# Two small loads moved ahead of the weights, 44 identity transposes ahead of the first product, and a weight split moved from before the first graph into graphs 1 and 2

## The chip, the cores and the metric

The kernel runs on one core of a Trainium2 chip. Its time is device time of one execution in microseconds (us); lower is better. A core has a matrix engine (TensorE, PE in the profile), a vector engine (VectorE, DVE), an activation engine (ScalarE, ACT), a general engine (GpSimd, POOL) and an engine that here only issues transfers (SyncE, SP). PEld is TensorE's load of stationary operands.

## What is computed

Two graph-attention layers with residual and layer norm over 32 graphs of 256 nodes with 256 features, all in float32:

```python
# layer 0: 8 heads of 64; layer 1: 4 heads of 64, no input norm
h = (x - mu) * rsqrt(var + eps) * gamma + beta
q, k, v = split(h @ w_qkv.T)
scores = where(adj | eye, q k^T * 64**-0.5, -1e9)
out0 = softmax(scores) v @ w_out.T + b_out
x = layernorm(x + out0)
# layer 1 the same with Wq, Wk, Wv, Wo, bo and mask adj
x = layernorm(x + out1)
```

The kernel gets float32 accuracy from float16 products: each operand is split into a high and a low float16 part (`*_hi`, `*_lo`), and a product is three products of parts.

## The kernel before, in words

A graph has 256 nodes, in two tiles of 128 rows. The program works through 64 graph steps (32 graphs of layer 0, then 32 of layer 1), and every engine has its own hand-written program over the same sequence of **iterations** `j` from -3 to 66. Iteration `j` does the attention of graph `j`, pair of heads by pair of heads (`p` = 0 to 3 in layer 0), and beside it the projections of graph `j + 1`, the input of graph `j + 2` and the output of graphs `j - 1` and `j - 2`. The first and last few iterations of a layer are written out, the others run in a loop. Semaphores alone tie the engines together; what one engine does is in the fixed order of its own program.

The first graph comes in like this. SP loads its input `x_in` (`load_input`), then the query and key weights of layer 0 into a staging area inside `mid` (L553), then `gamma_b` and `beta_b`, each one row of 256 numbers written to all 128 partitions (L557), then the second input, and then the value and output weights, the biases and the weights of layer 1. DVE and POOL make the statistics, ACT writes `normed` (L741), POOL multiplies by gamma into `scaled` (L610, it waits for both loads of gamma and beta) and adds beta into `h_in` (L615). ACT then writes the high part `h_split` (L755) and POOL the low part (L623), SP transposes both by DMA into `hT` (L471), and TensorE projects queries and keys (`queries_keys`, `split_product` L1054), one piece of 128 channels of each at a time, into two PSUM banks `work_ps` in turn. ACT takes the high part of each piece (L731) and DVE the low part (L908), which frees the bank.

The weights are split too, in eight **pieces**, each with one ACT instruction (L834) and one DVE instruction (L958) in `split_weights(it, p)`. The table `split_after` says at which iteration and pair: the four query/key pieces at (-2, 2), in ACT's order ahead of the high part of the first `h_split`; the values and the output weights of layer 0 at (-2, 3); and the two pieces of layer 1 (1536 and 512 columns) at (-1, 3), that is while graph 0 is being projected. The weights of layer 1 are read first by graph 32. The staging area is graphs 20 to 31 of `mid`, so `store` waits with graph 0's output until all pieces are split.

In the attention of a pair DVE masks the scores (`mask_pair`, L988), ACT exponentiates (L796), TensorE transposes the even head (L1143) into `probT_ps`, a DMA transposes the odd one, and TensorE multiplies by the values into `value_ps`, which DVE normalises into `attn` (L1012).

Of the kernel before, what the change touches and what calls it, by code (L numbers as in the profile page):

```python
# [32 lines left out]
P = 128  # L33
# [9 lines left out]
DMA = 16  # L43
# [6 lines left out]
ALL = 2 * GRAPHS  # L50
FIRST_J, LAST_J = -3, ALL + 2
PEEL = 4
POOL_ODD = ((1, 3), (0,))

# [37 lines left out]
def iteration_of(j):  # L93
    return Iteration(j // 2, j % 2)
# [78 lines left out]
def finished_graph(it):  # L173

    if it.layer is LAYER0:
        return Graph(it, -2)
    return None if it.fixed and it.j == GRAPHS else Graph(it, -3)
# [32 lines left out]
def due(count):  # L210

    return not isinstance(count, int) or count > 0

def over_graphs(eng, iteration):

    for j in range(FIRST_J, PEEL):
        iteration(iteration_of(j))
    for layer in LAYERS:  # L220
        last = layer.first + GRAPHS
        with eng.Fori((layer.first + PEEL) // 2, (last - PEEL) // 2) as i:
            iteration(Iteration(i, 0, layer))
            iteration(Iteration(i, 1, layer))
        for j in range(last - PEEL, min(last + PEEL - 1, LAST_J) + 1):
            iteration(iteration_of(j))

def build(nc, x, adj, gamma, beta, wqkv0, wo0, bo0, wq1, wk1, wv1, wo1, bo1, out):
    with ExitStack() as ctx:  # L230
        def sb(name, shape, dtype=F32):
            return ctx.enter_context(nc.sbuf_tensor(name, shape, dtype))

        def psum(name):
            return ctx.enter_context(nc.psum_tensor(name, [P, 512], F32))

        def sem(name):
            return ctx.enter_context(nc.semaphore(name))
# [3 lines left out]
        probT_ps, value_ps = psum("probT_ps"), psum("value_ps")  # L242
# [3 lines left out]
        ident = sb("ident", [P, P])  # L246
# [3 lines left out]
        gamma_b = sb("gamma_b", [P, EMB])  # L250
        beta_b = sb("beta_b", [P, EMB])
# [68 lines left out]
        x_normed, x_scaled, h_ready = sem("x_normed"), sem("x_scaled"), sem("h_ready")  # L320
# [23 lines left out]
        affine_loaded, biases_loaded = sem("affine_loaded"), sem("biases_loaded")  # L344
        weights_hi, weights_lo = sem("weights_hi"), sem("weights_lo")
# [15 lines left out]
        def of_role(array, ly, k):  # L361

            return array[:, :, 0:2 * ly.inner].rearrange("p c (r k n) -> p c r k n", k=2, n=P)[:, :, :, k, :]

        def of_pair(array, p):
            return array[:, :, 2 * P * p:2 * P * (p + 1)]

        def of_values(array, ly):
# [3 lines left out]
        pieces = [(qk_weights_loaded, 2 * ET * DMA, of_pair(stage0, p), of_pair(w0.w_hi, p), of_pair(w0.w_lo, p))  # L372
                  for p in range(LAYER0.pairs)]
# [5 lines left out]
        V_PIECE, OUT_PIECE = LAYER0.pairs, LAYER0.pairs + 1  # L379

        split_after = {(-2, 2): pieces[:V_PIECE], (-2, 3): pieces[V_PIECE:OUT_PIECE + 1],
                       (-1, 3): pieces[OUT_PIECE + 1:]}

        def pieces_after(it, p):
            return split_after.get((it.j, p), []) if it.fixed else []
# [1 line left out]
        def nodes_of(array, g):  # L387

            return array[bass.ds(g.index, 1)].rearrange("g (t p) c -> p (g t) c", p=P)

        def mid_of(g):
            return mid[:, bass.ds(g.index, 1)].rearrange("p g t e -> p (g t) e")
# [29 lines left out]
        def _(sp):  # L422
            by_row = "(c p) n -> p c n"

            def load_input(g):

                if not g.live:
                    return
                if g.layer is LAYER0:
                    if due(g.n - 1):  # L430
                        sp.wait_ge(x_normed, g.n - 1)
                    src = nodes_of(x, g)
                else:
                    if g.after(-2).layer is LAYER1:
                        sp.wait_ge(h_lo_done, g.n - 1)
                    else:
                        sp.wait_ge(x_normed, g.n - 1)
                    if g.it.fixed and g.index < GRAPHS:
                        sp.wait_ge(stored[g.par], DMA * (g.index // 2 + 1))
                    src = mid_of(g)  # L440
                sp.dma_start(x_in[g.par][:, :, :], src).then_inc(x_loaded[g.par], DMA)
# [61 lines left out]
            def store(g):  # L503

                if g is None or not g.live:
                    return
                if g.is_number(0):
                    sp.wait_ge(weights_lo, len(pieces))
                sp.wait_ge(finished, g.n + 1)
                dst = mid_of(g) if g.layer is LAYER0 else nodes_of(out, g)  # L510
                sp.dma_start(dst, y_out[g.par][:, :, :]).then_inc(stored[g.par], DMA)

            def iteration(it):

                for p in range(it.layer.pairs):
# [14 lines left out]
                    else:  # L530
# [7 lines left out]
                        if p == 1:  # L538
# [4 lines left out]
                            store(finished_graph(it))  # L543
                if it.fixed and it.j == GRAPHS + PEEL - 1:
                    for b in range(2):
                        sp.wait_ge(stored[b], DMA * GRAPHS // 2)

            load_input(Graph(iteration_of(0), 0))
            for k in range(2):  # L550
                rows = wqkv0[:, k * LAYER0.inner:(k + 1) * LAYER0.inner]
                for e in range(ET):
                    sp.dma_start(of_role(stage0, LAYER0, k)[:, e],  # L553
                                 rows[e * P:(e + 1) * P].rearrange("p (r n) -> p r n", n=P)).then_inc(
                                     qk_weights_loaded, DMA)
            for tile, row in ((gamma_b, gamma), (beta_b, beta)):
                sp.dma_start(tile[:, :], row.partition_broadcast(P)).then_inc(affine_loaded, DMA)  # L557
            load_input(Graph(iteration_of(0), 1))
            sp.dma_start(of_values(stage0, LAYER0), wqkv0[:, 2 * LAYER0.inner:].rearrange(by_row, p=P)).then_inc(
                v_weights_loaded, DMA)  # L560
# [15 lines left out]
        def _(pool):  # L576
# [66 lines left out]
            def odd_low(g, p):  # L643

                if not g.live or p not in POOL_ODD[g.layer.index]:
                    return
# [240 lines left out]
        def _(dve):  # L887
# [66 lines left out]
            def split_weights(it, p):  # L954
                for _, _, stage, hi, lo in pieces_after(it, p):

                    dve.wait_ge(weights_hi, [piece[2] is stage for piece in pieces].index(True) + 1)
                    nc.vector.scalar_tensor_tensor(out=lo, in0=stage, scalar=WSCALE, in1=hi,  # L958
                                                   op0=ALU.mult, op1=ALU.subtract).then_inc(weights_lo, 1)
# [9 lines left out]
            def odd_low(g, p):  # L969

                if not g.live or p in POOL_ODD[g.layer.index]:
                    return
# [76 lines left out]
        def _(pe):  # L1049
# [31 lines left out]
            def output_product(c, begin):  # L1081

                g = c.graph
                for half in range(2 - g.layer.index):
                    pe.wait_ge(attnT_loaded[g.half_buffer(half)], DMA * (g.half_turn() + 1))
                ly, w = c.graph.layer, weights[c.graph.layer.index]
                begun = any(kind == OUT_BEGIN for _, kind, _, _ in c.graph.it.plan())
                for t in range(NT):
                    if begun and begin != (t == 0):
                        continue  # L1090
                    m = split_product(work_ps[c.bank][:, t * EMB:(t + 1) * EMB],
                                      [(attn_block(c.graph, t, 0, p), attn_block(c.graph, t, 1, p),
                                        w.wo_hi[:, p, :], w.wo_lo[:, p, :]) for p in range(ly.pairs)])
                return m
# [79 lines left out]
            def works(it, slot):  # L1174
                for c, begin in chunks_and_begins(it, slot):
                    work(c, begin)

            def iteration(it):
                for p in range(it.layer.pairs):
# [3 lines left out]
                    works(it, 2 * p)  # L1183
                    works(it, 2 * p + 1)

            pe.wait_ge(constants, 6)
            over_graphs(pe, iteration)

# [20 lines left out]
```

## Time and profile before

| | us |
|---|---|
| median of 3 runs | 992.01 (989.24 to 992.61) |
| the profiled execution, its own time | 993.56 |
| its span, first to last instruction | 991.8 |
| TensorE busy | 920.2 (93%) |
| VectorE busy | 873.5 (88%) |
| ScalarE busy | 842.5 (85%) |
| GpSimd busy | 730.2 (74%) |

A busy TensorE is the time in which a matmul was in flight, from its issue to its modelled end, and not TensorE at its peak. Some 2 us of the execution's time lie outside the span.

### The profile page before, as it was taken

What the parts mean: (1) busy time and instruction counts of PE and PEld (TensorE: products, weight loads), DVE (VectorE), ACT (ScalarE), POOL (GpSimd) and SP (SyncE); (2) the same over time, 40 slices, a digit from 0 to 9 for tenths busy, and PEclk for the clock granted to TensorE, in tenths of its full rate; (3) what the DMA queues carried; (4) which work ended last, traced back from release to release, by engine and by line L of the source; (5) the groups of instructions that cost most, each with busy time, mean ns of one, the idle gap of its engine ahead of it and who ended that gap; (6) DMA issues with size and microseconds to landing.
All of it is one profiled execution on the core that took longest, in us unless ns stands there. A gap on an engine that the chain in (4) does not pass through costs nothing. (4 is left out here: it accounts for less than half of the span.)

```text
span 991.8 us, 36863 instructions
## 1 busy us (share of the span) xinstructions
PE 920.2 (93%) x11904; PEld 715.7 (72%) x11904; DVE 873.5 (88%) x2952; ACT 842.5 (85%) x1801; POOL 730.2 (74%) x875
## 2 busy tenths in 40 slices
PE   1899999999999999999999999999999999999983
PEld 1567767776777677767776777778788888888762
DVE  2889989898899899989998999888999999999984
ACT  3788888888888888888888889888889999999873
POOL 4567777777777777877777777577788788787754
PEclk9999999999999999999999999999999999999997
DMA  7367766656665666566656667889888888888884
GB/s 196 68 123 145 130 139 136 143 125 138 138 141 124 140 137 143 122 141 139 141 122 140 140 144 134 144 168 170 184 204 196 200 199 195 203 192 202 181 159 111
DMA packets 434230, 151.22 MB, mean 152 GB/s; under 512 B 392448, under 2 KB 421632, under 8 KB 434176
## 3 DMA queue, kind: packets, MB, share of 16 engines
q1 hardware_dynamic: 434176, 150.53, 71.3%
q8 instruction: 30, 0.49, 0.2%
q14 instruction: 24, 0.20, 0.1%
HBM read 24.64 MB, written 8.39 MB: 33 GB/s over the span
## 5 line engine op out<-in xcount | busy, mean ns | idle before, releaser
L988 DVE CUSTOM_DVE_ANT_0 score_ps<-score_ps,mask 128x256 f32<-128x256 f32 x768 | 302.8, 456 | 61.2 <-PE score_ps L1128 55.2
L796 ACT ACTIVATE prob<-score_ps,low_max 128x256 f32<-128x256 f32 x768 | 309.5, 471 | 24.8 <-DVE low_max L988 24.2
L1054 PE MATMUL work_ps<-hT,w_hi 128*128 128x256 f16 x1536 | 260.9, 274 | 22.0 <-DMA hT<-h_split 21.8
L1054 PE MATMUL work_ps<-hT,w_lo 128*128 128x256 f16 x768 | 210.4, 274 | 0.0
L648 POOL TENSOR_TENSOR prob_split<-prob,prob_split 128x512 f16<-128x512 f32 x96 | 111.1, 1158 | 100.0 <-ACT prob_split L784 100.0
L775 ACT ACTIVATE probT_hi<-probT_ps 128x512 f16<-128x512 f32 x192 | 114.6, 597 | 78.3 <-PE probT_ps L1143 73.4
L1054 PEld LDWEIGHTS work_ps<-hT,w_hi 128*128 128x128 f16 x1536 | 140.9, 98 | 41.9 <-issue 21.8
L1054 PE MATMUL work_ps<-w_hi,hT 128*128 128x512 f16 (+1 forms) x512 | 134.1, 326 | 21.6 <-DVE qk_lo L908 21.6
L1054 PE MATMUL work_ps<-wo_hi,attnT 128*128 128x256 f16 x768 | 142.3, 274 | 9.3 <-DMA attnT<-attn_split 7.2
L908 DVE SCALAR_TENSOR_TENSOR qk_lo<-work_ps,qk_hi 128x512 f16<-128x512 f32 x192 | 130.9, 682 | 13.8 <-ACT qk_hi L731 13.7
L1143 PE MATMUL probT_ps<-ident,prob 128*128 128x128 f32 x768 | 125.8, 286 | 3.4 <-DVE probT_lo L966 3.1
L632 POOL TENSOR_TENSOR attn_split<-attn,attn_split 128x512 f16<-128x512 f32 x96 | 122.9, 1281 | 7.7 <-ACT attn_split L766 7.5
L966 DVE TENSOR_TENSOR probT_lo<-probT_ps,probT_hi 128x512 f16<-128x512 f32 x192 | 127.7, 665 | 0.0
L659 POOL TENSOR_SCALAR mask<-adj_in 128x512 f32<-128x512 uint8 x64 | 123.5, 1929 | 0.0
L784 ACT ACTIVATE prob_split<-prob 128x512 f16<-128x512 f32 x192 | 122.0, 635 | 1.1
L731 ACT ACTIVATE qk_hi<-work_ps 128x512 f16<-128x512 f32 x192 | 115.5, 602 | 5.4 <-PE work_ps L1054 2.8
L1143 PEld LDWEIGHTS probT_ps<-ident,prob 128*128 128x128 f32 x768 | 80.5, 140 | 43.9 <-issue 42.1
L988 DVE DVE_READ_ACCUMULATOR2_ANT low_max<- 128x1 f32 x768 | 108.1, 141 | 0.0
L1128 PE MATMUL score_ps<-qk_hi 64*128 64x256 f16 x768 | 106.5, 274 | 0.0
L1054 PE MATMUL work_ps<-wo_lo,attnT 128*128 128x256 f16 x384 | 105.2, 274 | 0.0
L1128 PE MATMUL score_ps<-qk_hi,qk_lo 64*128 64x256 f16 x768 | 104.6, 269 | 0.0
L1128 PE MATMUL score_ps<-qk_lo,qk_hi 64*128 64x256 f16 x768 | 104.6, 269 | 0.0
(65 smaller groups left out, 2480.0 us busy)
## 6 DMA issues: line engine op xcount, KB each, us to landing
x_in<-in_x SPq DMA_DIRECT2D x32, 256.0 KB, 2.9
x_res<-in_x SPq DMA_DIRECT2D x32, 256.0 KB, 2.8
mid<-y_out SPq DMA_DIRECT2D x32, 256.0 KB, 2.5
x_in<-mid SPq DMA_DIRECT2D x32, 256.0 KB, 2.5
x_res<-mid SPq DMA_DIRECT2D x32, 256.0 KB, 2.5
out<-y_out SPq DMA_DIRECT2D x32, 256.0 KB, 2.6
adj_in<-in_adj SPq DMA_DIRECT2D x64, 64.0 KB, 2.2
oddT<-prob_split SPq DMA_TRANSPOSE x192, 3.3
```

The source lines that it names most:

```text
L632: nc.gpsimd.tensor_tensor(attn_split[b][:, :, 1, :], attn[b][:, :, :], attn_split[b][:, :, 0, :], ALU.subtract).then_inc(attn_lo_done, 1)
L659: nc.gpsimd.tensor_scalar(mask[g.par][:, :, :], adj_in[g.par][:, :, :], BIG, BIG, ALU.mult, ALU.subtract).then_inc(mask_raw if g.layer is ...
L731: e = nc.scalar.activation(qk_hi[:, qk_place(g, c.index), :], ps[:, :], ACT.Copy, scale=1 / WSCALE)
L775: nc.scalar.activation(probT_hi[p % 2][:, :, :], in_two(probT_ps), ACT.Copy).then_inc(probT_hi_done, 1)
L784: nc.scalar.activation(prob_split[p % 2][:, 0], prob[p % 2][1][:, :, :], ACT.Copy).then_inc(odd_hi_done, 1)
L796: e = nc.scalar.activation(prob[p % 2][b][:, qt, :], score_ps[p % 2][b][:, qt * NODES:(qt + 1) * NODES], ACT.Exp, bias=low_max[:, p % 2, b ...
L908: e = nc.vector.scalar_tensor_tensor(out=qk_lo[:, qk_place(g, c.index), :], in0=ps[:, :], scalar=1 / WSCALE, in1=qk_hi[:, qk_place(g, c.in ...
L966: nc.vector.tensor_tensor(probT_lo[p % 2][:, :, :], in_two(probT_ps), probT_hi[p % 2][:, :, :], ALU.subtract).then_inc(probT_lo_done, 1)
L988: e = nc.vector.tensor_tensor_reduce(sc, sc, mask[g.par][:, qt, :], -SCALE, BIG, ALU.add, ALU.min, low_max[:, p % 2, b, qt:qt + 1])
L1054: m = nc.tensor.matmul(dst, a, b, start=n == 0, stop=n == len(mms) - 1)
L1128: m = nc.tensor.matmul(score_ps[p % 2][b][:, qt * NODES:(qt + 1) * NODES], q[rows, at, qt * P:(qt + 1) * P], k[rows, at, NODES:], start=n ...
L1143: m = nc.tensor.transpose(probT_ps[:, at:at + P], prob[p % 2][0][:, qt, kt * P:(kt + 1) * P], ident[:, :])
```

## The change

Three edits. SP issues the loads of gamma and beta directly behind the first input, ahead of the four loads of query and key weights. TensorE, before its first projection, waits until `scaled` of graph 0 is written (`x_scaled`) and transposes the 128x128 float32 identity 44 times into `probT_ps`, whose content nobody reads. And the two split pieces of layer 1 move from iteration -1, pair 3, to iteration 1, pair 1 (the 1536 columns) and iteration 2, pair 1 (the 512 columns); `store` then waits with graph 0 for the pieces of layer 0 alone and with graph 3 for all.

```diff
+WARM_UP = 44
...
         split_after = {(-2, 2): pieces[:V_PIECE], (-2, 3): pieces[V_PIECE:OUT_PIECE + 1],
-                       (-1, 3): pieces[OUT_PIECE + 1:]}
+                       (1, 1): pieces[OUT_PIECE + 1:OUT_PIECE + 2], (2, 1): pieces[OUT_PIECE + 2:]}
...
                 if g.is_number(0):
+                    sp.wait_ge(weights_lo, OUT_PIECE + 1)
+                if g.is_number(PEEL - 1):
                     sp.wait_ge(weights_lo, len(pieces))
...
             load_input(Graph(iteration_of(0), 0))
+            for tile, row in ((gamma_b, gamma), (beta_b, beta)):
+                sp.dma_start(tile[:, :], row.partition_broadcast(P)).then_inc(affine_loaded, DMA)
             for k in range(2):
...
-            for tile, row in ((gamma_b, gamma), (beta_b, beta)):
-                sp.dma_start(tile[:, :], row.partition_broadcast(P)).then_inc(affine_loaded, DMA)
             load_input(Graph(iteration_of(0), 1))
...
+            def warm_up():
+
+                pe.wait_ge(x_scaled, 1)
+                for _ in range(WARM_UP):
+                    nc.tensor.transpose(probT_ps[:, 0:P], ident[:, :], ident[:, :])
+
             pe.wait_ge(constants, 6)
+            warm_up()
             over_graphs(pe, iteration)
```

On ScalarE, around the projection of graph 0, the program before has (`w_hi` and `wo_hi` are the split pieces, `qk_hi` and `v_hi` the high parts of the projections, `prob` the first exponentials):

```order
7 L741 ACTIVATE normed<-x_in,x_stats_nmr,x_stats_rstd 128x256 x2
8 L755 ACTIVATE h_split<-h_in 128x2x2x128
9 L731 ACTIVATE qk_hi<-work_ps 128x512 x2
10 L834 ACTIVATE w_hi<-mid 128x1536
11 L834 ACTIVATE wo_hi<-mid 128x512
12 L731 ACTIVATE qk_hi<-work_ps 128x512 x2
13 L735 ACTIVATE v_hi<-work_ps 128x8x64
14 L796 ACTIVATE prob<-score_ps,low_max 128x256 x4
```

After the change the same place reads:

```order
7 L744 ACTIVATE normed<-x_in,x_stats_nmr,x_stats_rstd 128x256 x2
8 L758 ACTIVATE h_split<-h_in 128x2x2x128
9 L734 ACTIVATE qk_hi<-work_ps 128x512 x4
10 L738 ACTIVATE v_hi<-work_ps 128x8x64
11 L799 ACTIVATE prob<-score_ps,low_max 128x256 x4
```

The two split pieces no longer stand between the second and the third piece of queries and keys; VectorE's program loses its two instructions between the third and the fourth `qk_lo` in the same way.

On VectorE, in iteration 1 behind the low part of pair 0's even head, the changed program has the new place of the larger piece:

```order
83 L969 TENSOR_TENSOR probT_lo<-probT_ps,probT_hi 128x512
84 L961 SCALAR_TENSOR_TENSOR w_lo<-mid,w_hi 128x1536
85 L1015 TENSOR_TENSOR attn<-value_ps,inv_sum 128x2x128
86 L991 ISA score_ps,low_max<-score_ps,mask 128x256
87 L991 ISA low_max 128x1
```

Before, `attn` and the mask of pair 2 followed `probT_lo` directly. On ScalarE the matching `w_hi` now stands ahead of `normed` and of pair 0's `probT_hi` in that iteration.

## Rows read from the trace of the kernel before

**Rows 1.** The page: the span of the profiled execution.

```profile
span 991.8 us, 36863 instructions
```

**Rows 2.** Busy time by stretch: us, busy of each engine (x instructions), clock, DMA.

```profile
150.00:250.00 100.00, 96.24 (x1230) 73.05 (x1230) 90.10 (x308) 87.56 (x188) 74.87 (x92) 1.00 0.64 137
```

**Rows 3.** Waits from 60 to 120 us: us in total, times, longest.

```profile
PE work_ps L1054 <- DVE qk_lo L908: 2.4, 3, 1.1
```

**Rows 4.** Timeline from the start: start, duration, engine, line, operation, [idle before <- releaser].

```profile
6.62 1.09 ACT L741 ACTIVATE normed<-x_in,x_stats_nmr,x_stats_rstd 128x256 f32<-128x256 f32 x2 [4.53 <-POOL x_stats_nmr L599]
8.06 2.19 ACT L834 ACTIVATE w_hi<-mid 128x512 f16<-128x512 f32 x4 [0.35 <-DMA mid<-in_wqkv]
...
11.82 1.26 POOL L610 TENSOR_TENSOR scaled<-normed,gamma_b 128x512 f32<-128x512 f32 x1 [5.24 <-DMA beta_b<-in_beta]
...
14.46 0.63 ACT L755 ACTIVATE h_split<-h_in 128x512 f16<-128x512 f32 x1 [4.21 <-POOL h_in L615]
14.70 0.67 SPq L450 DMA_DIRECT2D adj_in<-in_adj  x1
...
15.17 1.16 POOL L623 TENSOR_TENSOR h_split<-h_in,h_split 128x512 f16<-128x512 f32 x1 [0.74 <-ACT h_split L755]
...
16.43 1.36 SPq L471 DMA_TRANSPOSE hT<-h_split  x1
...
21.05 0.58 PE L1054 MATMUL work_ps<-hT,w_hi 128*128 128x256 f16 x2 [21.05 <-DMA hT<-h_split]
```

**Rows 5.** DMA issues from 0 to 60 us: KB each, median us from issue to landing.

```profile
mid<-in_wqkv SPq DMA_DIRECT2D x4, 256.0 KB, 4.4
...
gamma_b<-in_gamma SPq DMA_DIRECT2D x1, 128.0 KB, 5.5
beta_b<-in_beta SPq DMA_DIRECT2D x1, 128.0 KB, 7.5
```

**Rows 6.** Timeline of TensorE's first projections; each third matmul reads `w_lo`.

```profile
21.43 0.42 PE L1054 MATMUL work_ps<-hT,w_lo 128*128 128x256 f16 x1
...
25.27 0.42 PE L1054 MATMUL work_ps<-hT,w_lo 128*128 128x256 f16 x1
...
26.30 0.27 PE L1054 MATMUL work_ps<-hT,w_lo 128*128 128x256 f16 x1
...
26.63 0.27 PE L1054 MATMUL work_ps<-hT,w_lo 128*128 128x256 f16 x1
```

**Rows 7.** Timeline of the first four transposes and what follows; then a stretch near the end.

```profile
35.06 0.66 PE L1143 MATMUL probT_ps<-ident,prob 128*128 128x128 f32 x4
...
35.56 0.38 PE L1054 MATMUL work_ps<-hT,w_hi 128*128 128x256 f16 x2
...
975.00:980.00 5.00, 2.42 (x29) 1.99 (x30) 0.61 (x2) 1.72 (x3) 2.41 (x2) 0.50 0.50 123
```

**Rows 8.** Timeline of the layer-1 split and the first scores and mask.

```profile
26.77 1.48 ACT L834 ACTIVATE w_hi<-mid 128x1536 f16<-128x1536 f32 x1
...
28.15 0.62 ACT L834 ACTIVATE wo_hi<-mid 128x512 f16<-128x512 f32 x1
...
29.89 1.75 DVE L958 SCALAR_TENSOR_TENSOR w_lo<-mid,w_hi 128x1536 f16<-128x1536 f32 x1
...
31.44 0.28 PE L1128 MATMUL score_ps<-qk_hi 64*128 64x256 f16 x2
...
31.56 0.69 DVE L958 SCALAR_TENSOR_TENSOR wo_lo<-mid,wo_hi 128x512 f16<-128x512 f32 x1
...
32.76 0.42 DVE L988 CUSTOM_DVE_ANT_0 score_ps<-score_ps,mask 128x256 f32<-128x256 f32 x1
```

**Rows 9.** Timeline of iteration 1, behind its pair 1: idle times.

```profile
60.80 0.75 DVE L890 BATCH_NORM_STATS2 x_stats_parts<-x_in 128x6 f32<-128x256 f32 x2 [0.73 <-DMA x_in<-in_x]
...
65.19 1.24 ACT L796 ACTIVATE prob<-score_ps,low_max 128x256 f32<-128x256 f32 x3 [1.61 <-DVE low_max L988]
...
66.53 0.39 PE L1054 MATMUL work_ps<-w_hi,hT 128*128 128x512 f16 x1 [1.15 <-DVE qk_lo L908]
```

## The prediction

> **What bounds the kernel now.** I first read the page's span and the busy time by stretch. The span is 991.8 us [rows 1], and the profiled execution as a whole took 993.56. In a stretch of 100 us in the middle of layer 0, TensorE has a matmul in flight for 96.24 us, VectorE is busy for 90.10 and ScalarE for 87.56 [rows 2]. So no engine is the bound alone: three engines hand small blocks to each other through two PSUM banks, and each is nearly full. The waits say the same: from 60 to 120 us TensorE stood still 2.4 us for the low parts `qk_lo`, in three iterations [rows 3]. Two things follow for the reader. A delay that is put into such a chain is hardly caught up later, because there is no engine with room to catch up in. And a microsecond won before the chain has filled is won for good, because nothing later is tied to the clock on the wall. The change touches only the first 80 us, so the whole question is by how much the chain starts earlier and what it then loses in graphs 1 and 2.
>
> Then I followed the timeline from the start. `normed` ends at 6.62 + 1.09 = 7.71, but POOL starts `scaled` only at 11.82, released by the landing of beta. From there it is a plain chain: ACT's high part at 14.46, POOL's low part at 15.17 to 16.33, the DMA transpose at 16.43, and TensorE's first matmul at 21.05 [rows 4]. Gamma and beta took 5.5 and 7.5 us to land, behind four weight loads of 256 KB each [rows 5]. TensorE then ran its first products slowly: from 21.43 to 25.27 there are 18 matmuls of 256 columns, 0.213 us each; from 26.30 to 26.63 there are three, 0.11 each [rows 6]. This is the half clock of 1.2 GHz and the full one of 2.4; the rise lies at about 26.0, after some five microseconds of dense matmuls. Last, the split of layer 1's weights stands in ACT's queue at 26.77 to 28.77 and in DVE's at 29.89 to 32.25, and the first mask follows at 32.76, although the first scores started at 31.44 [rows 8].
>
> **Term A, gamma and beta first: -1.0 us.** With both loads directly behind the first input they should be there by 7.71, so `scaled` and `h_in` are done at about 7.8 + 2.6 = 10.4 (2.6 is the way from 11.82 to ACT's start at 14.46). The next thing late is then something else: in ACT's order the four query/key pieces (2.19 us) stand ahead of the high part, and they wait for weights that now come behind gamma and beta. Before, these weights landed at 8.06 and beta at 11.8 [rows 4]. The new landing of the weights is bounded by 9.2 (8.06 plus the issue of two loads, taken as nearly 0.6 us each from the adjacency's 0.67) and by 11.8, when the same bytes had all landed before. I take 10.5. Then the pieces end at 12.7, and the low part 1.87 later (14.46 to 16.33), at 14.6, with 13.3 and 15.9 as the ends. But SP still works through its list of first loads: its issue of the adjacency ends at 14.70 + 0.67 = 15.37 [rows 4], and the list is as long as before. So the transpose goes out at 15.4 in place of 16.43. Issue to landing took 21.05 - 16.43 = 4.6 us. It shares the queue with the last weights, and their bytes are the same: at worst it lands when it did (0). At best the transfer itself also gets a microsecond shorter (-2.3). I take the shift of the issue, -1.0, and the first matmul at 20.0.
>
> **Term B, the 44 transposes: -2.1 us.** Four transposes of this form take (35.56 - 35.06)/4 = 0.125 us each at the full clock [rows 7], so by the ratio of rows 6 some 0.25 at half. They start when `scaled` is written, 7.8 + 1.3 = 9.1. If the clock rises after some five microseconds of them, 20 are slow and 24 fast, and they end at 9.1 + 5.0 + 3.0 = 17.1; if it never rises they end at 9.1 + 11.0 = 20.1. Both are about ahead of the 20.0 of term A, so they delay nothing by more than 0.1. The cold stretch of rows 6 holds (26.0 - 21.05)/0.213 = 23 matmuls, each 0.107 too long: 2.5 us is the upper end, nothing the lower. What of it reaches the first mask I worked out with the two banks: a piece needs 1.3 us of matmuls warm, then 0.6 on ACT and 0.7 on DVE. From 20.0 the four pieces end on TensorE at 21.4, 22.8, 24.3 and 25.9 (DVE's statistics of one input stand between the first and second low part and cost about 0.5), the values at 27.2, and the scores come at 27.4 to 28.2. Cold, the same reckoning ends at 30.3. The difference is 2.1.
>
> The Trainium skill, page "TensorE: Matmul & The Clock Gate", Part 4 (PE-mode transpose), states a rule against this: in transpose mode the full clock does not engage, since transposes don't count as a busy array in the same way. No row here can decide it, because every transpose of this trace stands among matmuls. By that rule term B would be nothing.
>
> **Term C, the split taken out of the start: -1.4 us.** Without it ACT takes the third piece about 1.1 us sooner (its matmuls end at about 27.6, ACT came at 28.77), the values and the scores move by 0.9, and DVE has its fourth low part behind it when the scores come. Reckoned with everything else as before, the first mask starts at 31.35 in place of 32.76. The ends are 0.9 (TensorE's share alone) and 2.4 (DVE's two instructions whole) [rows 8].
>
> **Term D, the split put into graphs 1 and 2: +1.8 us.** The same instructions cost 1.48 + 0.62 on ACT and 1.75 + 0.69 on DVE [rows 8], 4.5 us if every one of them stood on the path one behind the other. In iteration 1 ACT's piece stands ahead of `normed` and `probT_hi`, and DVE's ahead of `attn`, which frees `value_ps` for TensorE, and of the mask of pair 2. Queued behind them are the exponentials of pairs 1 and 2 and the next low parts, for which TensorE already waits 1.15 us at 66.53. To soak it up there is 0.73 us on DVE at 60.80 and 1.61 on ACT at 65.19 [rows 9]. ACT's delay overlaps with DVE's, so I count DVE's 1.75 plus about 0.3 of ACT's push less 0.73, that is 1.3 for the large piece. For the small one I take 0.5, two thirds of its 0.69. The lower end is 0.6, if the slower DVE work that stands there also shrinks; the upper end 4.5.
>
> The stores cost nothing: layer 0's output is no longer held for these pieces, and graph 3's output is finished only iterations after the last piece.
>
> **The sum.** -1.0 - 2.1 - 1.4 + 1.8 = -2.7. The profiled execution would take 993.56 - 2.7 = 990.9. It lies 1.55 above the median of the runs, so the median goes from 992.01 to 989.3, 0.27% less. About 0.3% (3.0 us) is what a measurement of this kernel can tell from no change.
>
> **The rivals.** *The cover is good (0.20):* as in the sum, but graphs 1 and 2 soak up nearly all of term D, the idle of rows 9 being 2.3 us in all. Term D is 0.6: 992.01 - 1.0 - 2.1 - 1.4 + 0.6 = 988.1. Against it: the idle stands behind waits and not in one place.
>
> *The transposes do not do what they are for (0.22):* either they never raise the clock, or it falls again between 17.1 and 20.0. For the second speaks that near the end, with TensorE busy 2.42 us of 5, the clock stood at 0.50 [rows 7]; against it, that here 44 dense transposes and soon dense matmuls stand on either side of the gap. Then B is nothing: 992.01 - 1.0 - 1.4 + 1.8 = 991.4. By the skill's rule above the time is this one too. If the query/key weights also land at 12.3 or later, term A is gone as well, and the time is 992.4.
>
> *The chain settles in a worse place (0.08), the one that ends slower:* iterations 1 and 2 come out with DVE a step further behind TensorE, and the wait for `qk_lo`, 0.8 us per iteration now [rows 3], is longer in every iteration of layer 0. It decides from 0.19 us per iteration: 30 x 0.19 = 5.7, less 2.7, is +3.0. At 0.25 the time would be 992.01 - 2.7 + 7.5 = 996.8. Against it: such a chain forgets a disturbance when its order is fixed, and all iterations of the loop run through the same two banks.
>
> *The sum as forecast (0.50)*, with its own range 987.7 to 990.8.
>
> **How the numbers follow.** The likeliest case gives 989.3. Its range straddles the 0.3% bound at 989.0: I give 0.20 of its 0.50 to faster and 0.30 to the same. The good cover gives 0.18 to faster and 0.02 to the same; the failed transposes 0.20 to the same and 0.02 to faster (if the transfer gets shorter by the full 2.3); the worse place 0.08 to slower. So faster 0.40, same 0.52, slower 0.08. The range reaches from the good cover with the upper ends of A and C, 992.01 - 2.3 - 2.1 - 2.4 + 0.6 = 985.8, to the failed transposes with term A gone and half a microsecond more of term D, 992.9; about 0.18 is left outside.
>
> **What would show it.** In the changed profile: `scaled` at about 7.8; the query/key pieces at about 10.5, the low part done by 15; the transpose at 15.4; the first projection at 20.0 with 0.11 us from matmul to matmul, and the transposes before it in two paces; the first mask at 28.2 against 32.76, 4.5 earlier; and a mark of iteration 3, some 100 us in, only 2.7 earlier than before. If the first mask is 4.5 earlier and the end less than 1.5, term D was too small. If the first projections keep 0.213, term B fails. If `scaled` still waits for beta, or ACT for the weights beyond 12.3, term A fails.

## The result and the profile after

The changed kernel is slower: 994.69 us median (992.08 to 997.06, 16 runs) against 991.9 (988.76 to 994.78, 16 runs), ratio 1.0029, 95% interval 1.0018 to 1.0040. I had forecast 989.3, so 2.7 us less, and it is 2.8 us more.

The page's head, to compare with [rows 1]:

```profile
span 993.8 us, 36952 instructions
PEclk9999999999999999999999999999999999999995
```

The timeline of the start answers to [rows 4] and [rows 8] (start, us, engine, what is done, and in brackets the wait ahead of it and what ended it):

```profile
7.74 1.26 POOL L613 TENSOR_TENSOR scaled<-normed,gamma_b 128x512 f32<-128x512 f32 x1 [1.34 <-DMA beta_b<-in_beta]
...
9.15 6.74 PE L1193 MATMUL probT_ps<-ident 128*128 128x128 f32 x44 [9.15 <-POOL scaled L613]
...
11.30 2.19 ACT L837 ACTIVATE w_hi<-mid 128x512 f16<-128x512 f32 x4 [3.78 <-DMA mid<-in_wqkv]
...
14.09 1.40 POOL L626 TENSOR_TENSOR h_split<-h_in,h_split 128x512 f16<-128x512 f32 x1 [3.74 <-ACT h_split L758]
...
15.59 1.39 SPq L472 DMA_TRANSPOSE hT<-h_split  x1
...
20.33 0.58 PE L1057 MATMUL work_ps<-hT,w_hi 128*128 128x256 f16 x2 [4.45 <-DMA hT<-h_split]
...
28.93 0.28 PE L1131 MATMUL score_ps<-qk_hi 64*128 64x256 f16 x2
...
29.95 0.43 DVE L991 CUSTOM_DVE_ANT_0 score_ps<-score_ps,mask 128x256 f32<-128x256 f32 x1 [0.88 <-PE score_ps L1131]
```

The start went as forecast up to the first product: `scaled` comes at 7.74, the transpose at 15.59 and the first product at 20.33, where I had 20.0. Then it did not. The first projections kept the slow pace until 22.9, and the first mask comes at 29.95, only 2.81 us earlier than before and not 4.5. Busy time by stretch shows what TensorE did (columns: stretch, its us, busy time and instructions of PE, PEld, DVE, ACT and POOL, granted clock, share and GB/s of the DMA engines):

```profile
8.00:12.70 4.70, 3.55 (x17) 3.58 (x18) 0.74 (x2) 1.40 (x3) 2.27 (x2) 1.00 1.12 336
12.70:16.00 3.30, 3.18 (x29) 2.94 (x27) 3.17 (x8) 3.27 (x5) 1.81 (x2) 1.00 1.15 323
```

The same view with TensorE alone, from the first product on (stretch, its us, busy and matmuls, clock, DMA share and GB/s):

```profile
20.30:22.90 2.60, 2.57 (x13) 0.50 0.09 29
23.00:24.00 1.00, 1.00 (x11) 1.00 0.00 0
```

And with all engines in graph 0:

```profile
36.62:40.03 3.41, 3.15 (x33) 2.51 (x33) 2.73 (x12) 3.38 (x9) 3.11 (x4) 0.50 0.38 101
```

To see where the 2.81 us went, I took the same mark in both traces, the start of a mask, and SP's issue of a graph's adjacency further on. Change against before, in us:

| mark | after |
|---|---|
| graph 0, masks of pairs 0, 1, 2 | -2.81, -2.80, -2.80 |
| graph 0, pair 3; graph 1, pair 0 | -1.86, -1.29 |
| graph 1, pairs 1, 2, 3 | -1.72, +0.63, -0.40 |
| graph 2, pairs 1, 2, 3 | -0.40, +0.61, +0.43 |
| adjacency of graphs 8, 29, 34 | +0.46, +1.00, +1.04 |
| adjacency of graphs 44, 61 | +2.44, +2.47 |
| adjacency of graph 63 (at 944.5) | -0.46 |
| end of the span | +2.0 |

These marks come from one execution of each kernel. They say where time goes, and are no measure of it: the profiled execution of e3 below is 4.2 us under the median of its runs, that of e10 3.7 above.

Five places: 1.5 us lost in the later part of graph 0, 1.7 in graphs 1 and 2, 0.6 in the loop of layer 0, 1.4 in the passage between the layers, and at the end 2.9 won and 2.5 lost again. The last of these is a stretch in which the clock stayed down (changed kernel, the windows with TensorE alone):

```profile
960.00:970.00 10.00, 6.79 (x102) 0.92 0.80 155
970.00:980.00 10.00, 7.38 (x70) 0.50 0.53 135
980.00:990.00 10.00, 4.01 (x19) 0.50 0.21 52
```

Before, the same stretches had a mean clock of 1.00, 0.75 and 0.84 and the matmuls of that end were done by 984. Each single run reports its mean clock: 0.9869 over the 16 runs of the changed kernel, 0.9908 to 0.9913 over four sets of some 30 runs of the kernel before.

### The profile page after: what moved, and what is told of

The parts are those of the page before. It is cut to its first block and busy times, and to the rows that moved or that the text cites. A ratio compares the mean times of both kernels' runs of the same rounds, so it can differ in the third digit from the quotient of the medians.

```text
span 993.8 us, 36952 instructions
## 1 busy us (share of the span) xinstructions
PE 929.7 (94%) x11948; PEld 724.7 (73%) x11948; DVE 873.2 (88%) x2952; ACT 843.4 (85%) x1801; POOL 732.8 (74%) x875
## 5 line engine op out<-in xcount | busy, mean ns | idle before, releaser
L1057 PE MATMUL work_ps<-wo_hi,attnT 128*128 128x256 f16 x768 | 144.7, 277 | 10.6 <-DMA attnT<-attn_split 7.9
```

The source lines that it names most:

```text
L1057: m = nc.tensor.matmul(dst, a, b, start=n == 0, stop=n == len(mms) - 1)
```

## The experiments

Three theories. **Theory 1:** the moved split is the loss. **Theory 2:** the transposes are, because they change when the clock falls later. **Theory 3** came from the passage between the layers, where nothing in the change does any work: 44 transposes are 88 more instructions in TensorE's stream (a load and a matmul each), and the places at which the stream is fetched by DMA move.

**Each edit alone or in pairs.** e1 moves only the loads, e2 adds only the transposes, e3 moves only the split, e4 is loads and transposes, e7 loads and split; each is the kernel before with that part of the diff of the change.

> Only gamma and beta ahead of the weights; no transposes, the split as before. Theory 1 (the moved split is the loss, the start is a gain): the transpose goes out about 0.8 us sooner, TensorE starts at 20.3, and the whole is 0.8 us faster than before (ratio 0.999). Theory 2 (the transposes are the loss, because they shift when the clock rises and falls afterwards): the same 0.8 us. Rival (anything won at the start is given back by the end, in the passage between the layers and in the tail): ratio 1.000 with a first mask 0.8 earlier.

> Only the 44 transposes, which start when scaled is written at 13.1 and so end near 20, about 1 us ahead of the first product. Theory 1: the clock stays up through the first products and the first mask is 1 to 2 us earlier; ratio 0.998 to 0.999. Theory 2: the clock is up at the first product but falls once in graph 0, where TensorE has gaps, as it did in the changed kernel at 36.6; ratio 1.001 or more.

> Only the split of layer 1's weights moved to (1, 1) and (2, 1). Theory 1: the first mask 1.4 us earlier, then 0.9 lost in iteration 1 and 0.8 in iteration 2, so 0.3 us slower at iteration 3; with what follows the whole is slower by 0.3 to 2.8 us, up to the full loss of the change (ratio 1.0003 to 1.003). Theory 2: ratio 1.000 to 1.0005.

> The changed kernel with the split left where it was before. Theory 1: the start stays about 1.5 us earlier, no loss in graphs 1 and 2: 1 to 2 us faster than before (ratio 0.998 to 0.999). Theory 2: the clock falls ahead of the first product and again in graph 0, and the whole is 1 to 3 us slower than before (ratio 1.001 to 1.003).

> The changed kernel without the transposes. Theory 1 (the moved split is the largest loss): still slower than before, since the split alone measured a ratio of 1.0037 and the loads 0.999: about 1.002 to 1.003, 994 to 995. Theory 2 (the transposes are the loss, through the clock): about 991 to 992. If the parts simply add, 1.0027.

> The split alone once more, since its five runs spread from 991.4 to 996.1. Theory 1: again slower than before, ratio 1.001 to 1.004, the loss in the written-out iterations 1 and 2 as in its first trace (about 1.9 us given back by iteration 3). Rival (the first measurement was chance): ratio 1.000 to 1.0005, as that trace's span suggests.

| run | ratio (95%) | first mask | adjacency of graph 8 | graphs 34 to 44 |
|---|---|---|---|---|
| e1_loads | 0.9990 (0.9978 to 1.0002) | -1.36 | -2.54 | +0.20 |
| e2_warm | 1.0003 (0.9992 to 1.0013) | -1.79 | -0.61 | +1.29 |
| e3_split | 1.0037 (1.0024 to 1.0050) | -2.03 | -0.24 | -0.20 |
| e12_split_again | 1.0028 (1.0018 to 1.0039) | -1.97 | +1.22 | +0.54 |
| e4_loads_warm | 1.0014 (1.0002 to 1.0025) | -3.10 | -0.73 | +0.96 |
| e7_loads_split | 1.0013 (0.9997 to 1.0029) | -2.22 | +1.30 | +0.45 |

The loads alone gain 1 us, as expected, though the interval reaches no change. The split alone costs 2.8 to 3.7 us; on top of the loads it costs 2.3 (e7 against e1), on top of loads and transposes 1.5 (the changed kernel against e4). The transposes alone cost 0.3 us, on top of the loads 2.4 (e4 against e1), on top of loads and split 1.6 (the changed kernel against e7). So the parts do not add, and both the split and the transposes lose time; e7 lies between what theory 1 and theory 2 gave it. Of theory 2, the fall in graph 0 is there in e2 and e4, but in e4 the clock did not fall ahead of the first product, as it had been expected to. The last column speaks for theory 3: the passage costs 1 to 1.3 us more in each kernel with 44 written-out transposes and at most 0.5 in each without. Between e3 and e12, one kernel, it differs by 0.75.

The column of the first mask needs care. In e5, e16 and e13 below nothing is taken out of the start, and their first masks come 0.39, 0.94 and 1.68 us earlier than before's all the same. This is e13's, to compare with 32.76 in [rows 8]:

```profile
31.08 0.42 DVE L997 CUSTOM_DVE_ANT_0 score_ps<-score_ps,mask 128x256 f32<-128x256 f32 x1
```

What differs is when the clock rose behind the first product: 5.0 us behind it in before's trace, 3.1 in e13's, 2.9 in e3's, 3.8 in e12's. So most of the -2.03 of e3 is not the split's. From the first product to the first mask, at like rises of the clock, the removal of the split is worth 0.7 us (e3 against e13) to 1.2 (e12 against e16, e7 against e1), and where the first product finds the full clock 0.2 to 0.7 (e8, e14 and e15, with the split moved, against e4 and e11).

e3 and e12 are one kernel in two executions, and up to graph 8 their marks part in one place. The same stretch of graph 0 of e3, TensorE alone:

```profile
38.32:41.70 3.38, 3.18 (x47) 1.00 0.44 103
```

The execution e12:

```profile
36.00:38.30 2.30, 0.63 (x4) 1.00 0.71 151
38.32:41.70 3.38, 3.13 (x33) 0.50 0.46 114
```

In e12 the clock fell behind a stretch in which TensorE was busy 0.63 us of 2.3; it did 33 matmuls where e3 did 47, and its next mask was 1.35 us worse. This is how graph 0 costs up to 1.5 us in a run. A stretch of 0.63 us busy does not bring the fall each time: before's trace has one like it at 38 to 40 and kept its clock. The clock also fell between 55 and 60 us in the traces of e3, e7, e8, e12, e13 and e14, all with the split put into graph 1. Which execution it hits varies, so it is part of the spread of all these kernels.

**The instruction stream alone.** e5 and its repetition e16 put instructions without work ahead of everything; e6 fills the changed kernel's stream to 256 more than before (there 168, ahead of the transposes).

```diff
+            for _ in range(88):
+                pe.sem_inc(pe_passed, 1)
             pe.wait_ge(constants, 6)
```

> The kernel before with 88 semaphore increments on TensorE's queue at the very start, as many instructions as the 44 transposes are, done long before the first product and without any work of the array. Theory 3 (the longer instruction stream shifts the places at which TensorE's instructions are fetched by DMA, and these fetches stretch the issue of a DMA transpose that other engines wait for): the large fetches of the written-out iterations fall 3 to 5 us away from where they were, and the passage from layer 0 to layer 1 costs 0.5 to 1.5 us more, ratio 1.0005 to 1.0015. Rival (the clock and the moved work alone do it): nothing changes, ratio 1.000, no step in the passage.

> The 88 semaphore increments on TensorE alone once more. Theory 3: 1 to 2 us slower than before again, ratio 1.001 to 1.002, large instruction fetches at the same places as in its first trace (between 675 and 706 us, 5 us away from before). Rival: ratio 1.000.

> The changed kernel with 168 semaphore increments ahead of the transposes, so that TensorE's stream is 256 instructions longer than before, which by the size of a fetch (16 KB) should be one whole fetch. The transposes may start 1 to 2 us later. Theory 3: the fetches of the written-out iterations lie again where they lay before the change, the step of 1.5 us between graphs 34 and 40 is gone, and the time is 1 to 1.5 us less than the changed kernel's 994.7, about 993.4. Rival: the step stays and the time with it, 994.7.

Measured: e5 1.0016 (0.9998 to 1.0034), e16 1.0022 (1.0005 to 1.0038). 88 empty instructions cost 1.6 to 2.2 us, though the first interval alone would still allow none. They are over at 14.3, ahead of the first product at 20.7. The passage from graph 34 to 44 costs 1.10 and 1.08. The fetches are packets of 16 KB on a queue of their own, q8 in the profile, and come about every 10 us in the written-out parts, not at all in the loops. Aligned at graph 34, they start at 670.2, 681.2, 690.5 and 700.2 before; at 675.7, 685.7, 695.7 and 705.1 in the changed kernel, and within 0.8 us of these in e2, e4, e5 and e16; and in e6 at 670.3, 681.2, 690.8 and 700.0 again. There the passage costs -0.14. So the place of the fetches follows the length of the stream alone. e6 as a whole took 1004.94 us (1.0130, 1.0104 to 1.0155), because 168 increments, 0.15 us each in the trace, kept TensorE until 26.5: its first mask came 9.39 us late. Its time says nothing; its passage is what I wanted, and I had expected one or two microseconds of delay.

What such a fetch does is seen on SP, where the issue of a DMA transpose usually takes 1.23 to 1.4 us. Timeline of SP in the kernel before:

```profile
685.52 1.31 SPq L499 DMA_TRANSPOSE oddT<-prob_split  x1
687.01 1.23 SPq L471 DMA_TRANSPOSE hT<-h_split  x1
...
690.09 1.84 SPq L499 DMA_TRANSPOSE oddT<-prob_split  x1
```

And in the changed kernel:

```profile
686.24 2.44 SPq L500 DMA_TRANSPOSE oddT<-prob_split  x1
688.86 1.23 SPq L472 DMA_TRANSPOSE hT<-h_split  x1
...
691.56 1.29 SPq L500 DMA_TRANSPOSE oddT<-prob_split  x1
```

The fetches lie at 690.5 and 686.7, inside the two long issues. Before, the transpose behind which nothing urgent is queued is stretched; now it is the one with `hT` next in the queue, and TensorE waited for `hT`: 

```profile
692.14 0.38 PE L1057 MATMUL work_ps<-hT,w_hi 128*128 128x256 f16 x2 [0.80 <-DMA hT<-h_split]
```

In graph 1 the same happens to a load. In e5 a fetch starts 1.0 us behind the issue of `x_in`, which takes 4.8 us to land; before, the nearest fetch comes at 60.1, in the last half microsecond of the load, and it takes 3.2. DMA queues and issues of e5 from 57.5 to 59.9, first the queue of the fetches, then the load:

```profile
q8 instruction: 1, 0.02, 2.4%
x_in<-in_x SPq DMA_DIRECT2D x1, 256.0 KB, 4.8
```

The timeline of DVE in e5 shows its wait for that load, which was 0.73 in [rows 9]:

```profile
62.69 0.75 DVE L891 BATCH_NORM_STATS2 x_stats_parts<-x_in 128x6 f32<-128x256 f32 x2 [2.31 <-DMA x_in<-in_x]
```

These are two places. The same holds over all 18 traces: of the 453 transpose issues that overlap a packet of q8, 275 took 1.6 us or more, and of the 5883 others 3. Of the loads of `x_in` behind 40 us, 71 had such a packet in flight, and a quarter of them took over 4.1 us to land; of 434 without, none did. So fetch and stretched transfer go together, and e5, e16 and e6 show that moving the fetches costs or spares time. How the one slows the other no trace shows.

**The transposes in a loop.** A loop of 4 or 7 times 11 does the same work with about 30 more instructions than before, and 77 transposes reach up to the first product, as 78 do written out (e8). What is recorded for e8 says that the split is where it was before. It is not: e8 is the changed kernel with `WARM_UP = 78` and nothing else, so its split is moved.

```diff
-                for _ in range(WARM_UP):
-                    nc.tensor.transpose(probT_ps[:, 0:P], ident[:, :], ident[:, :])
+                with pe.Fori(0, 4):
+                    for _ in range(11):
+                        nc.tensor.transpose(probT_ps[:, 0:P], ident[:, :], ident[:, :])
```

> Loads first and 78 transposes in place of 44, the split where it was before; the transposes reach to about 20, when the first product can start. Theory 2 (the gap of 4.5 us between the transposes and the first product lets the clock fall): no fall ahead of the first product, the first mask 1 us earlier than with 44 in the runs where it had fallen; time as with 44 (993.3) or up to 1 us less, because the fall in graph 0 stays. Theory 3: as with 44 in the passage, but by another amount, since the stream is 156 instructions longer and not 88.

> Loads first and the 44 transposes written as a loop of 4 times 11, so that TensorE's stream is some 30 instructions longer instead of 88; the split as before. Theory 3: without the step of 1 us in the passage between the layers this is 1 us or more better than the same written out (993.2), about 992; with the gain of the loads and a warm start it could reach 990.5. Rival (the transposes themselves cost, through the clock): 993.2 as written out.

> As the first of these, with 7 times 11 transposes, which reach to about 20 us. If the fall of the clock in the gap ahead of the first product costs something, this is 0.5 us or so faster than with 44; if not, the same.

> The changed kernel with the same transposes as a loop. Theory 3: the step between graphs 34 and 40 (1.5 us) is gone and the time is 1 to 1.5 us under the changed kernel's 994.6, about 993.3, still slower than before, because the moved split costs more than it saves. Rival: 994.6.

> All three edits, with 77 transposes in a loop. Against the same with the split unmoved (ratio 0.9968): if the moved split costs what it cost alone (2.8 to 3.7 us), the ratio is 0.9995 to 1.0005; if its cost was the clock's fall in graph 0 that came with it, and the clock stays up here, 0.997 to 0.998.

| run | transposes | split | ratio (95%) |
|---|---|---|---|
| e4_loads_warm | 44 written out | unmoved | 1.0014 (1.0002 to 1.0025) |
| e9_loads_loop44 | 44 in a loop | unmoved | 0.9979 (0.9968 to 0.9990) |
| e11_loads_loop77 | 77 in a loop | unmoved | 0.9968 (0.9956 to 0.9981) |
| changed kernel | 44 written out | moved | 1.0029 (1.0018 to 1.0040) |
| e8_warm78 | 78 written out | moved | 0.9999 (0.9985 to 1.0013) |
| e10_full_loop44 | 44 in a loop | moved | 0.9997 (0.9985 to 1.0008) |
| e14_full_loop77 | 77 in a loop | moved | 1.0000 (0.9987 to 1.0013) |

Writing the same 44 transposes as a loop gains 3.5 us with the split unmoved and 3.2 with all edits, more than I expected (1 to 1.5). But with 77 or 78 it gains nothing: e8 and e14, both with the split moved, are equal, although e8's stream is 156 instructions longer than before's. So the price is not one of length. It came with 88 more instructions, with work (e4, the changed kernel) and without (e5, e16), and not with 156; in e6, 256 more, the fetches lie where they lay before. That fits theory 3, by which the place of the fetches decides, but no run tells why one place is bad. The passage between the layers does not: it costs +0.24 in e9, +1.22 in e8, +1.41 in e11, +2.25 in e14 and +2.57 in e10, and all of these are faster than the changed kernel with its +1.39.

Nor does the clock at the first product explain the changed kernel's loss. e10 has the same edits and the same fall, and is 3.2 us faster. These are the first products in e4 and in e10, with the idle time ahead of them:

```profile
19.75 0.38 PE L1055 MATMUL work_ps<-hT,w_hi 128*128 128x256 f16 x2 [3.11 <-DMA hT<-h_split]
...
20.14 0.58 PE L1057 MATMUL work_ps<-hT,w_hi 128*128 128x256 f16 x2 [4.59 <-DMA hT<-h_split]
```

In e4 the clock stayed up through 3.11 us. In e10, and in e9 with 3.72, it was down at the first product. With 77 or 78 transposes it was up in all four traces (e8, e11, e14, e15).

e11 is the best version, 990.02 us against 992.22 for before in the same set. Its first product finds the full clock, and the first mask comes 2.95 us early and stays 3.5 early at graph 8. Timeline of TensorE in e11:

```profile
9.22 9.99 PE L1192 MATMUL probT_ps<-ident 128*128 128x128 f32 x77 [9.22 <-POOL scaled L611]
19.88 0.38 PE L1055 MATMUL work_ps<-hT,w_hi 128*128 128x256 f16 x2 [0.66 <-DMA hT<-h_split]
20.09 0.27 PE L1055 MATMUL work_ps<-hT,w_lo 128*128 128x256 f16 x1
20.20 0.38 PE L1055 MATMUL work_ps<-hT,w_hi 128*128 128x256 f16 x2
20.42 0.27 PE L1055 MATMUL work_ps<-hT,w_lo 128*128 128x256 f16 x1
```

Three matmuls take 0.33 us from the start, where they took 0.64 in the changed kernel up to 22.9. What filling the gap is worth in time depends on the rest: 3.0 us written out (e8 against the changed kernel, intervals apart), 1.1 in a loop with the split unmoved (e11 against e9, intervals overlap), -0.3 in a loop with it moved (e14 against e10).

**The split inserted, moved and cut.** e13 keeps the split where it was and does the two pieces a second time at (1, 1) and (2, 1), into buffers nobody reads. e15 is e14 with six pieces of 384 or 256 columns, one each behind pairs 0 to 2 of iterations 1 and 2.

```diff
+                       (-1, 3): pieces[OUT_PIECE + 1:OUT_PIECE + 3],
+                       (1, 1): pieces[OUT_PIECE + 3:OUT_PIECE + 4], (2, 1): pieces[OUT_PIECE + 4:]}
```

> The kernel before, which also does the two split pieces of layer 1 a second time at (1, 1) and (2, 1), into buffers that nobody reads. If the insertion is what costs, it loses 1.8 us in the marks of iterations 1 and 2 and is 2 to 4 us slower in time (ratio 1.002 to 1.004), more than moving the pieces (1.003), since nothing is saved. If it costs only because the start of graph 0 runs differently without the pieces there, the ratio is 1.000 to 1.001.

> As the one before, with the split in six parts of 384 or 256 columns, one each behind pairs 0, 1 and 2 of iterations 1 and 2. If small parts fit into idle places of ACT and DVE, it is 0.5 to 1.5 us faster than with two pieces; if the chain has no room at all, every part costs its 0.4 to 0.5 us on each engine and it is the same or slower.

e13 measures 1.0019 (1.0008 to 1.0030): the insertion costs 1.9 us. Moving the pieces costs 2.8 to 3.7 us alone, 2.3 with the loads, 1.5 with loads and written-out transposes, 1.8 in a loop of 44 (e10 against e9) and 3.2 in the best version (e14 against e11). So moving is no better than doing them twice: what their removal gives at the first mask does not show in the time. e15 is 1.0014 (0.9999 to 1.0029), not better than two pieces (e14, 1.0000), against my expectation: small parts did not find idle places.

The timeline of the changed kernel in iteration 1 shows the insertion on DVE and who waits:

```profile
54.93 0.69 DVE L969 TENSOR_TENSOR probT_lo<-probT_ps,probT_hi 128x512 f16<-128x512 f32 x1 [0.48 <-ACT probT_hi L778]
55.54 1.83 DVE L961 SCALAR_TENSOR_TENSOR w_lo<-mid,w_hi 128x1536 f16<-128x1536 f32 x1
57.30 0.41 DVE L1015 TENSOR_TENSOR attn<-value_ps,inv_sum 128x256 f32<-128x256 f32 x1
57.63 0.42 DVE L991 CUSTOM_DVE_ANT_0 score_ps<-score_ps,mask 128x256 f32<-128x256 f32 x1
```

The timeline of TensorE at the same place:

```profile
57.86 0.19 PE L1170 MATMUL value_ps<-v_hi,probT_hi 128*128 128x65 f16 x1 [1.46 <-DVE attn L1015]
```

`attn` stands behind `w_lo`, and TensorE stood still 1.46 us for it. The mask of pair 2 is 2.35 us worse, and 1.0 of that is won back by pair 3.

## Why the prediction was wrong, point by point

**Term A (loads, -1.0)** held: e1 measures 1 us. The weights came at 11.30, late within my bounds, and the transpose at 15.59 against 15.4.

**Term B (transposes, -2.1)** is the step that failed. On top of the loads the transposes cost 2.4 us (e4 against e1), on top of loads and split 1.6 (the changed kernel against e7). Two things were wrong in it. First, I priced them as array time ahead of an idle engine, "they delay nothing by more than 0.1", and their 88 instructions were not in the sum. 88 instructions without work cost 1.6 to 2.2 us (e5, e16), and the same 44 transposes cost 3.2 to 3.5 more written out than in a loop. Second, I had them end at 17.1 and the first product at 20.0. They took 0.21 us each at the half clock and not 0.25, the clock rose 3.6 us behind the first and not five, and they ended at 15.9: the idle time was 4.45 us, the clock fell in it, and the projections kept 0.213 up to 22.9, which I had named as the sign that term B fails. One of my rivals named this fall and gave 991.4. It missed the larger part: with the same fall e10 measures 0.9997 and the changed kernel 1.0029. At the mark, where the first product finds the full clock, the first mask comes 1.6 to 1.7 us earlier than with the loads alone (e4, e11), near my 2.1.

The Trainium skill's rule that transposes don't bring the full clock ("TensorE: Matmul & The Clock Gate", Part 4) does not hold here: 27 of the 44 ran at the full clock, and nothing but transposes had raised it.

**Term C (split taken out, -1.4)** was right in size at the mark, 0.7 to 1.2 with the slow clock at the start, but only 0.2 to 0.7 where the first product finds the full clock. So B and C could not be added as they stood. My premise was that a microsecond won before the chain fills is won for good. It held in e11, 3.0 us early at the first mask and 3.1 at the end of the span. It did not where the clock fell in graph 0 or a wait in graph 1 grew: e4 is 3.10 early at the first mask and 0.73 at graph 8.

**Term D (split put in, +1.8)** had the right size: the marks lose 1.7 between graph 1 and graph 2, and e13 measures 1.9. The mechanism too: DVE's piece ahead of `attn`.

Put together along one row of kernels: -1.0 for the loads (e1), +2.4 for the transposes (e4), +1.5 for the split (the changed kernel), in all +2.9, where I had -1.0, -2.1 and +0.4. Each step is uncertain by more than a microsecond, and in another order the transposes and the split share it otherwise (+1.6 and +2.3), but in each the transposes lose what they were to win. That they and the split cost the time is measured; how the 88 instructions do it remains open.

My slower rival, a worse place in every iteration of the loop, did not happen: graphs 8 to 29 drift by 0.5 us in all. The chance of 0.08 for slower was far too small, since the sum took each engine's instructions as free wherever the engine was idle.

**What stays open.** Why 88 more instructions cost time and 156 do not. How much of the end is the kernel's own: all kernels with more instructions on TensorE, looped ones too, win 1.5 to 3.1 us between graphs 61 and 63 and then lose 0.8 to 2.5, mostly at the low clock; only e6, whose fetches lie where before's do, wins 0.6, as the kernels without added instructions do (0.3 to 0.9). And what sets the mean clock of a run: it is low with the split moved in e3, e7, e10, e12, e14 and the changed kernel (0.9869 to 0.9888), but also with it unmoved in e4 and e9 (0.9888, 0.9879), and 0.9900 and 0.9903 with it moved in e8 and e15; before has 0.991.

## What to carry to other kernels

Instructions that an idle engine does for nothing are still instructions in its stream: in a program with long written-out parts, measure filler work in a loop too, and the same number of empty instructions, before believing what it does. A clock that was raised must be kept up to the first real work, so size the filler by the gap that it has to bridge, not by the time that the clock takes to rise. Work taken out of a thin start and put into a full pipeline costs what its insertion costs; a better mark at the start is no gain until a mark past the written-out part still shows it. And a mark of one trace against one other is not a measurement: three kernels with an unchanged start had first masks 0.4 to 1.7 us earlier than before's.

## What the runs showed of the hardware

- Transposes of a 128x128 float32 identity raised TensorE's clock from 1.2 to 2.4 GHz, with 17 of them started and nothing else done by then. They took 0.21 us each before the rise and 0.12 after it.
- With TensorE idle for 4.45 us (changed kernel), 4.59 (e10) or 3.72 (e9) the clock was down again at the first product; with 3.11 (e4) or 0.66 (e11) it stayed up. In graph 0 it fell in one execution of a kernel and not in another. In kernels without transposes it rose 2.9 to 5.4 us behind the first product.
- TensorE's instruction fetches are packets of 16 KB on a DMA queue of their own, some 10 us apart in written-out code and none in the loops; their places moved with the number of instructions in its stream, and with 256 more they were back. Of the transpose issues that overlapped one, 275 of 453 took 1.6 us or more, up to 2.8, and not 1.24; of the others 3 of 5883.
- A semaphore increment took 0.15 us on TensorE's queue: 88 of them lasted from 0.9 to 14.3 us, 168 until 26.5, which delayed the first mask by 12.2 us against the changed kernel.
